# Reordering the engine programs of a gated delta rule stage on one core

## The chip, the cores and the metric

One core of a Trainium2 chip runs the whole program in one launch. The metric is the device time of that launch in microseconds. Five engines work side by side, each through its own list of instructions and in that list's order: TensorE (PE, with its weight loads as PEld), VectorE (DVE), ScalarE (ACT), GpSimd (POOL), and SyncE (SP), which issues most DMAs; GpSimd issues some too. Engines wait for each other through semaphores that count up.

## The reference, cut to what matters

The model has two layers of attention and feed-forward over 16 sequences of 512 tokens and 256 channels. The change lies in the second attention, a gated delta rule with 4 heads, keys of 64 and values of 128:

```python
h = _rmsnorm(_layernorm(x, ln1_g, ln1_b), rms_in_w)
q = _causal_conv_silu(h @ Wq, conv_q_w).reshape(b, t, H, Kd)      # k and v likewise
q, k = _l2norm(q) * Kd ** (-0.5), _l2norm(k)
g = -jnp.exp(A_log) * jax.nn.softplus(h @ Wa + dt_bias)           # decay rates
beta = jax.nn.sigmoid(h @ Wb)

def step(S, inp):
    q_t, k_t, v_t, g_t, b_t = inp
    S = S * jnp.exp(g_t)[..., None, None]
    kv = jnp.einsum('bhk,bhkv->bhv', k_t, S)
    delta = (v_t - kv) * b_t[..., None]
    S = S + k_t[..., :, None] * delta[..., None, :]
    o = jnp.einsum('bhk,bhkv->bhv', q_t, S)
    return (S, o)

o = _rmsnorm(o, o_norm_w) * jax.nn.silu((h @ Wg).reshape(b, t, H, Vd))
x = x + o.reshape(b, t, VAL_DIM) @ Wo
x_out = jax.nn.gelu(_layernorm(x, ln2_g, ln2_b) @ W2 + b2, approximate=False) + x
```

## The kernel before

The function `delta_rule` computes this in chunks of 128 tokens, four to a sequence (t = 0 to 3), one sequence b at a time. Within a chunk the recurrence is turned into the inverse of a triangular 128 by 128 matrix per head. Its diagonal blocks of 16 by 16 leave nAT by DMA, are inverted on GpSimd (`invert_blocks`) and come back by DMA into T, which ScalarE has reset to zero before (`restart`). TensorE, ScalarE and VectorE then merge blocks in three levels, 4, 5 and 6: `first_half` (transposes of T and a product), `half_level` on ScalarE (copies U and Y out of the banks), `second_half` (products) and `merge` on VectorE. Chunks 0 and 1 are pair 0 and are inverted together, then chunks 2 and 3, pair 1.

Each engine has a function `period` that writes out its order of work by hand; one call works on four sequences at once: `here` (b: inversion and the first two chunks of the recurrence), `front` (b + 1: projections, convolution, unit vectors, rates, channel-wise turns), `past` (b - 1: the last two chunks, gate, output and dense layer) and `ln` (b + 2: layer norm); `end` stands for what is left of b - 2. Periods run from b = -2 to 17; those from 1 to 14 have nearly all parts. Nothing but these orders and the semaphores sets when something runs.

Names the steps below need, with the line that the profile shows for them:

- TensorE: `project` (L2337) and `to_tokens` (L2344, transposes that wait for silu) share the two FRONT banks; `rates` (L2352), `reach` (L2429), `channels` (L2372); `chunk(t, 0)` (L2391 and L2395, products with the state S), `chunk(t, 1)` (L2401), `chunk(t, 2)` (L2408, L2412); `spread_rates` (L2420); `key_products` (L2441, L2442); `first_half` (L2457, L2461); `second_half` (L2473, and L2475 at level 6); `turn_o`, `mix_out` (L2489), `turn_n` (L2498), `dense` (L2506), `turn_h` (L2330); `gate` (L2382).
- VectorE: `conv` (L1743), `lengths` (L1752), `unit` (L1760, L1761), `rates` (L1769 to L1785), `keys_beta` (L1790, makes kb), `scan` (L1813), `key_decays` (L1822, makes nAT), `merge` (L1839 at level 6), `chunk(t, 0)` (L1856, R), `chunk(t, 2)` (L1862, S), `bias` (L1902).
- ScalarE: `tap` (L2056), `conv_silu` (L2061), `spread_out` (L2071), `rates` (L2077 to L2084), `channel` (L2090), `decay_keys` (L2097), `squares_qk` (L2102), `gate` (L2120), `chunk(t, 0)` (L2135, QSe), `restart` (L2144), `half_level` (L2150 U, L2152 Y), `gelu` (L2167).

`dense(p, b)` writes half p of the dense layer into the bank SIDE; half 1 waits until `bias(0)` has read half 0. `key_products(0)` writes four banks, SIDE among them, and waits for both scans, for the level 6 merges of the sequence before and for `bias(1)`. `key_products(1)` waits for `merge(6, 0)` and `merge(6, 1)`. The block sends on SP and GpSimd wait for `key_decays`. Two small facts of the helpers:

```python
def done(name, n, ins):            # the engine waits for its own result
    ins.then_inc(s[name], 1)
    wait(name, n)
```

Of the kernel before, what the change touches and what calls it, by code (L numbers as in the profile page):

```python
# [16 lines left out]
P = 128  # L17
# [1330 lines left out]
def delta_rule(nc, x1_rows, slots_out, get_at, weight, ln1_g, ln1_b, rms_w, wq, wk, wv, conv_q, conv_k, conv_v, wa, dt_bias, a_log, wb, wg,  # L1348
               o_norm, wo, ln2_g, ln2_b, w2, b2, x2_rows, hT_rows, blocks_out, blocks_in, x3_wide, fc1, fc2, out_rows):

    with ExitStack() as ctx:
# [126 lines left out]
        with nc.Block() as block:  # L1478
# [197 lines left out]
            def _(dve):  # L1676
# [78 lines left out]
                def unit(b):  # L1755
                    wait, done = waiter(dve, b)
                    link = Chain(dve, qk_step, b)
                    wait("l2r", 1)
                    sq4 = ssq[:].rearrange("p (t a h) -> p t a h", t=TT, a=2)
                    link(ts(sq4[:, :, 0, :], sq4[:, :, 0, :], float(KD) ** -0.5, None, ALU.mult))  # L1760
                    done("qn", 1, tt(qk3, qk3, ssq[:].rearrange("p (t g) -> p t g", t=TT).unsqueeze(3).broadcast_to([P, TT, 2 * DH, KD]), ALU.mult))  # L1761
# [155 lines left out]
                def period(b, u, here=False, front=False, ln=False, past=False, end=False):  # L1917
# [63 lines left out]
                    if front:  # L1981
                        unit(b + 1)
                        rates(0, b + 1)
                        rates(1, b + 1)
                        keys_beta(b + 1)
# [29 lines left out]
                    if ln:  # L2015
                        rms(1, b + 2)
                    if front:
                        scan(0, b + 1)
                        scan(1, b + 1)
                    if past:  # L2020
                        bias(0, b - 1)
# [3 lines left out]
                    if past:  # L2025
                        bias(1, b - 1)
# [5 lines left out]
            def _(act):  # L2032
# [136 lines left out]
                def period(b, u, here=False, front=False, ln=False, past=False, end=False):  # L2169
# [10 lines left out]
                    if past:  # L2180
                        chunk(2, 1, b - 1, w)
                        gate(0, b - 1)
                    if front:
                        conv_silu(0, b + 1)
# [47 lines left out]
                    if past:  # L2232
                        squares(3, b - 1)
                    if front:
                        squares_qk(b + 1)
                        tap(6, b + 1)
                    if here:
                        half_level(6, 0, b)
                        half_level(6, 1, b)
                    if front:  # L2240
                        spread_out(5, b + 1)
# [15 lines left out]
                    if front:  # L2257
                        conv_silu(7, b + 1)
                    if here:
                        chunk(0, 0, b, u)  # L2260
                    if front:
                        spread_out(7, b + 1)
                    if past:
                        turned_o(3, b - 1)
                    if front:
                        rates(0, b + 1, w)
                    if here:
                        chunk(0, 1, b, u)
                        decay_keys(2, b)
                    if front:  # L2270
                        rates(1, b + 1, w)
                    if here:
                        decay_keys(3, b)
                        restart(1, b)
                    if front and here:
                        act.wait_ge(s["ks"], b * TT + 2)
                    if front:
                        channel(0, 0, b + 1, w)
                        channel(0, 1, b + 1, w)
# [458 lines left out]
```

## Time and profile before

| | us |
|---|---|
| time, median of 3 runs | 4360.05 (4355.06 to 4362.02) |
| profiled execution | 4346.4 |
| its span, first to last instruction | 4344.8 |
| TensorE busy in the span | 3884.9 (89%) |
| VectorE, ScalarE, GpSimd busy | 2465.0, 1990.0, 1196.7 |

The profiled execution is one more run, 13.65 us under the median of the others; 1.6 us of it lie outside its span. The delta rule stage runs from about 2050 to 3860 us of the span; ahead of it lie the linear attention, the routing and the experts, behind it the last feed-forward. A row of the timeline shows the start, the duration, the engine and line, the operation with what it writes and reads, how many instructions were merged into it, and in brackets the idle time of the engine ahead of it with what ended it. The granted clock is a share of 2.4 GHz: 1.00 is 2.4, 0.50 is 1.2.

### The profile page before, as it was taken

Reading aid. Unit: us, or ns where it says so; the run is one execution under the profiler, and the core shown is the slowest. Engines: PE = TensorE matmul, PEld = TensorE weight load, DVE = VectorE, ACT = ScalarE, POOL = GpSimd, SP = SyncE. Lnnn points to the kernel's source line nnn. Section 1 sums busy time; section 2 is a strip of 40 time slices with the busy share of each in tenths; the row PEclk is TensorE's granted clock in tenths of the full one; section 3 lists DMA queues with packets and bytes.
Section 4 is the critical chain, followed back from the end, with each engine's and each line's share of the span. In section 5 each row is a group of like instructions: output and inputs, shape, how many; then the busy total and the mean of one; then the engine's idle time right before and its main releaser. Section 6 shows DMA issues by size and latency. Waiting matters only on the chain. (4 is left out here: it accounts for less than half of the span.)

```text
span 4344.8 us, 69246 instructions
## 1 busy us (share of the span) xinstructions
PE 3884.9 (89%) x23860; PEld 2993.3 (69%) x23860; DVE 2465.0 (57%) x5456; ACT 1990.0 (46%) x4069; POOL 1196.7 (28%) x1878
## 2 busy tenths in 40 slices
PE   6788888598999999998489999999999999879998
PEld 3555555367888888887267777777777777656665
DVE  6888888462222222221568888888888887421111
ACT  5666666111211212211357777777777777432221
POOL 0111111101122122121345444455455453200000
PEclk8889989699999999999689999999999999889999
DMA  1011001154555555554211111111111111111111
GB/s 36 30 34 41 31 31 33 39 143 161 189 184 181 191 179 183 189 177 162 62 40 40 45 50 45 50 45 45 49 47 45 45 45 27 56 35 53 54 58 48
DMA packets 199445, 347.09 MB, mean 80 GB/s; under 512 B 75396, under 2 KB 150404, under 8 KB 180996
## 3 DMA queue, kind: packets, MB, share of 16 engines
q1 hardware_dynamic: 169284, 271.16, 19.6%
q0 software_dynamic: 29904, 72.65, 5.7%
q8 instruction: 144, 2.36, 0.2%
q14 instruction: 113, 0.93, 0.1%
HBM read 276.61 MB, written 68.16 MB: 79 GB/s over the span
## 5 line engine op out<-in xcount | busy, mean ns | idle before, releaser
L525 ACT ACTIVATE moe_rel<-moe_fc 128x512 f32<-128x512 f32 x284 | 169.5, 597 | 798.4 <-PE moe_fc L490 798.4
L490 PE MATMUL moe_fc<-moe_xT,moe_win 128*128 128x256 f32 x2272 | 503.7, 380 | 1.5 <-issue 0.8
L501 PE MATMUL moe_o<-moe_wout,moe_hT 128*128 128x256 f32 x2272 | 502.0, 379 | 0.0
L490 PEld LDWEIGHTS moe_fc<-moe_xT,moe_win 128*128 128x128 f32 x2272 | 432.7, 191 | 61.1 <-issue 2.1
L501 PEld LDWEIGHTS moe_o<-moe_wout,moe_hT 128*128 128x128 f32 x2272 | 426.4, 190 | 55.0
L549 DVE TENSOR_TENSOR moe_hT<-moe_rel 128x512 f32<-128x512 f32 x284 | 196.6, 692 | 360.7 <-ACT moe_rel L525 360.7
L1743 DVE SCALAR_TENSOR_TENSOR gdr_y<-gdr_bank,gdr_cw,gdr_y 128x511 f32<-128x511 f32 (+2 forms) x384 | 287.3, 748 | 37.3 <-ACT gdr_y L2056 22.9
L558 DVE COPY moe_osb<-moe_o 128x512 f32<-128x512 f32 x71 | 49.1, 691 | 425.0 <-PE moe_o L501 425.0
L2337 PE MATMUL gdr_bank<-gdr_hT,gdr_wqkv 128*128 128x512 f32 x512 | 258.2, 634 | 13.4 <-ACT gdr_qk L2071 7.8
L1305 PE MATMUL gdr_bank<-gdr_hT,gdr_wqkv 128*128 128x512 f32 x512 | 225.3, 599 | 3.5 <-ACT gdr_hT L1323 3.5
L1338 DVE TENSOR_TENSOR gdr_kb<-gdr_bank,gdr_x 128x512 f32<-128x512 f32 x32 | 20.6, 685 | 366.4 <-PE gdr_bank L1314 366.4
L446 POOL COPY moe_ix<-slot_token 128x2 uint32 (+1 forms) x71 | 12.5, 177 | 667.0 <-DMA slots_out<-moe_osb 481.2
L1305 PEld LDWEIGHTS gdr_bank<-gdr_hT,gdr_wqkv 128*128 128x128 f32 x512 | 98.3, 192 | 121.1 <-issue 120.4
L2461 PE MATMUL gdr_bank<-gdr_T,gdr_nAT 128*128 128x64 f32 (+1 forms) x1536 | 177.6, 260 | 0.0
L2337 PEld LDWEIGHTS gdr_bank<-gdr_hT,gdr_wqkv 128*128 128x128 f32 x512 | 92.4, 196 | 123.4 <-issue 80.0
L2457 PE MATMUL gdr_bank<-gdr_ident,gdr_T 128*128 128x128 f32 x768 | 121.2, 282 | 58.8 <-DMA gdr_T<-blocks_in 38.8
L2461 PEld LDWEIGHTS gdr_bank<-gdr_T,gdr_nAT 128*128 128x128 f32 (+1 forms) x1536 | 165.3, 179 | 10.7 <-issue 10.7
L450 POOL DMA_INDIRECT moe_xin<-token_rows,moe_ix x142 | 137.3, 967 | 82.8 <-POOL moe_ix L446 58.2
L1638 POOL TENSOR_TENSOR gdr_vblk<-gdr_vblk,gdr_tblk 64x14 f32<-64x14 f32 (+6 forms) x448 | 147.5, 329 | 35.1
L2457 PEld LDWEIGHTS gdr_bank<-gdr_ident,gdr_T 128*128 128x128 f32 x768 | 90.0, 146 | 96.6 <-issue 92.4
L2150 ACT COPY gdr_U<-gdr_bank 128x512 f32<-128x512 f32 x192 | 112.4, 585 | 95.8 <-PE gdr_bank L2457 91.5
L1327 ACT ACTIVATE gdr_sq<-gdr_bank 128x512 f32<-128x512 f32 x64 | 38.2, 597 | 257.1 <-PE gdr_bank L1305 257.1
(393 smaller groups left out, 8786.2 us busy)
## 6 DMA issues: line engine op xcount, KB each, us to landing
moe_win<-in_moe_w SPq DMA_DIRECT2D x71, 1024.0 KB, 7.8
moe_wout<-in_moe_w SPq DMA_DIRECT2D x71, 1024.0 KB, 5.2
slots_out<-moe_osb POOLq DMA_DIRECT2D x71, 256.0 KB, 7.5
gdr_fz<-mixed_rows SPq DMA_DIRECT2D x18, 512.0 KB, 3.8
gla_xp<-in_xT_rows SPq DMA_DIRECT2D x16, 512.0 KB, 4.6
gla_xres<-in_x_rows SPq DMA_DIRECT2D x16, 512.0 KB, 3.7
token_rows<-gla_x POOLq DMA_DIRECT2D x16, 512.0 KB, 3.4
rt_W<-in_fc_b SPq DMA_DIRECT2D x32, 256.0 KB, 3.3
```

Of the source, the lines that this page charges most:

```text
L450: nc.gpsimd.indirect_dma_start(xin[t][:], None, x_rows, bass.IndirectOffsetOnAxis(ap=ix[:, t:t + 1], axis=0)).then_inc(x_in, 16)
L490: ins = nc.tensor.matmul(fc_ps[j][:, m % 2, :], win[u][:, c, m * P:(m + 1) * P], xT[:, c, :], start=(c == 0), stop=(c == DT - 1))
L501: ins = nc.tensor.matmul(o_ps[u][:, t, :], hT[u][:, k, t * P:(t + 1) * P], wout[u][:, k, :], start=(k == 0), stop=(k == FT - 1))
L525: nc.scalar.activation(rel[:, j, :, :], fc_ps[j][:], ACT.Relu).then_inc(relu_done, 1)
L549: nc.vector.tensor_tensor(hT[u][:, 2 * j:2 * j + 2, :], rel[:, j, :, :], rel[:, j, :, :], ALU.mult).then_inc(h_ready, 1)
L1305: ins = nc.tensor.matmul(fc_ps[m % 4][:], win[:, c, m * P:(m + 1) * P], xT[:, c, :], start=(c == 0), stop=(c == DT - 1))
L1638: ins = step(vblk[:, m + 1:, 0:m], vblk[:, m + 1:, 0:m], tblk[:, 0:n, 0:m], ALU.add)
L1743: ins = stt(y[:, n % 4, d:L], bank[FRONT[n % 2]][:, 0:L - d], cw[:, n, 3 - d:4 - d], y[:, n % 4, d:L], ALU.mult, ALU.add)
L2150: done("U", n, copy(U[t][:], heads(bank[UT][:])))
L2337: ins = mm(bank[FRONT[n % 2]][:], wqkv[:, c, n * P:(n + 1) * P], hT[:, c, :], start=(c == 0), stop=(c == DT - 1))
L2457: ins = tp(bank[UT][:, h * P:(h + 1) * P], T[:, i, h, :], ident[:])
L2461: ins = mm(bank[YZ[i]][rows_of(lv), h * HP:(h + 1) * HP].rearrange("p (m n) -> p m n", n=half), nAT[:, i, h, rows_of(lv)], first, start=Tr ...
```

## The change

Only orders change; every instruction is the same but for VectorE's `unit`, which is cut into two parts (the scale of the lengths, and the product with the vectors).

- TensorE: `key_products(0, b)` goes ahead of `chunk(2, 0, b - 1)`; `rates(b + 1)` ahead of `to_tokens(7, b + 1)`; at the period's end `dense(1)` and `second_half(6, 3)` go ahead of `turn_h`.
- VectorE: `unit(0)`, `rates(0)`, `unit(1)`, `keys_beta`, `rates(1)` instead of `unit`, `rates(0)`, `rates(1)`, `keys_beta`; `bias(0)` ahead of the scans of pair 0, `bias(1)` ahead of the merges of level 6.
- ScalarE: `conv_silu(0)` ahead of `gate(0)`; `half_level(6, 0)` ahead of `squares_qk` and `half_level(6, 1)` behind it, both ahead of `tap(6)`; `spread_out(7)` and `rates(0)` ahead of `turned_o(3)` and of `chunk(0, 0)`; `restart(1)` from behind `decay_keys(3)` to ahead of `rates(1)`; `decay_keys(2)` behind `rates(1)`; `decay_keys(3)` between the copies `channel(0, 1)` and `channel(0, 2)`.

```diff
@@ -1752,13 +1752,15 @@
                     link(v.tensor_reduce(ssq[:].rearrange("p (t g) -> p t g", t=TT), sq3, AX_X, ALU.add))
                     done("l2v", 1, ts(ssq[:], ssq[:], 1.0, RMS_EPS, ALU.mult, ALU.add))
-                def unit(b):
-                    wait, done = waiter(dve, b)
-                    link = Chain(dve, qk_step, b)
-                    wait("l2r", 1)
-                    sq4 = ssq[:].rearrange("p (t a h) -> p t a h", t=TT, a=2)
-                    link(ts(sq4[:, :, 0, :], sq4[:, :, 0, :], float(KD) ** -0.5, None, ALU.mult))
-                    done("qn", 1, tt(qk3, qk3, ssq[:].rearrange("p (t g) -> p t g", t=TT).unsqueeze(3).broadcast_to([P, TT, 2 * DH, KD]), ALU.mult))
+                def unit(part, b):
+                    wait, done = waiter(dve, b)
+                    if part == 0:
+                        link = Chain(dve, qk_step, b)
+                        wait("l2r", 1)
+                        sq4 = ssq[:].rearrange("p (t a h) -> p t a h", t=TT, a=2)
+                        link(ts(sq4[:, :, 0, :], sq4[:, :, 0, :], float(KD) ** -0.5, None, ALU.mult))
+                    else:
+                        done("qn", 1, tt(qk3, qk3, ssq[:].rearrange("p (t g) -> p t g", t=TT).unsqueeze(3).broadcast_to([P, TT, 2 * DH, KD]), ALU.mult))
                 def rates(part, b):
                     wait, done = waiter(dve, b)
@@ -1979,10 +1981,11 @@
                     if here:
                         chunk(0, 0, b, u)
                     if front:
-                        unit(b + 1)
+                        unit(0, b + 1)
                         rates(0, b + 1)
+                        unit(1, b + 1)
+                        keys_beta(b + 1)
                         rates(1, b + 1)
-                        keys_beta(b + 1)
                     if here:
                         chunk(0, 2, b, u)
                     if past:
@@ -2014,16 +2017,16 @@
                         values_beta(1, b + 1, w)
                     if ln:
                         rms(1, b + 2)
+                    if past:
+                        bias(0, b - 1)
                     if front:
                         scan(0, b + 1)
                         scan(1, b + 1)
                     if past:
-                        bias(0, b - 1)
+                        bias(1, b - 1)
                     if here:
                         merge(6, 2, b)
                         merge(6, 3, b)
-                    if past:
-                        bias(1, b - 1)
                 loop(period)
                 fc_vector(dve)
@@ -2179,9 +2182,11 @@
                         tap(1, b + 1)
                     if past:
                         chunk(2, 1, b - 1, w)
+                    if front:
+                        conv_silu(0, b + 1)
+                    if past:
                         gate(0, b - 1)
                     if front:
-                        conv_silu(0, b + 1)
                         spread_out(0, b + 1)
                     if past:
                         gate(1, b - 1)
@@ -2231,13 +2236,14 @@
                         conv_silu(5, b + 1)
                     if past:
                         squares(3, b - 1)
+                    if here:
+                        half_level(6, 0, b)
                     if front:
                         squares_qk(b + 1)
+                    if here:
+                        half_level(6, 1, b)
+                    if front:
                         tap(6, b + 1)
-                    if here:
-                        half_level(6, 0, b)
-                        half_level(6, 1, b)
-                    if front:
                         spread_out(5, b + 1)
                     if past:
                         for h in range(DH):
@@ -2256,27 +2262,26 @@
                         turned_o(2, b - 1)
                     if front:
                         conv_silu(7, b + 1)
+                        spread_out(7, b + 1)
+                        rates(0, b + 1, w)
+                    if past:
+                        turned_o(3, b - 1)
                     if here:
                         chunk(0, 0, b, u)
-                    if front:
-                        spread_out(7, b + 1)
-                    if past:
-                        turned_o(3, b - 1)
-                    if front:
-                        rates(0, b + 1, w)
-                    if here:
                         chunk(0, 1, b, u)
+                        restart(1, b)
+                    if front:
+                        rates(1, b + 1, w)
+                    if here:
                         decay_keys(2, b)
-                    if front:
-                        rates(1, b + 1, w)
-                    if here:
-                        decay_keys(3, b)
-                        restart(1, b)
                     if front and here:
                         act.wait_ge(s["ks"], b * TT + 2)
                     if front:
                         channel(0, 0, b + 1, w)
                         channel(0, 1, b + 1, w)
+                    if here:
+                        decay_keys(3, b)
+                    if front:
                         channel(0, 2, b + 1, w)
                         channel(1, 0, b + 1, w)
                     if here:
@@ -2511,14 +2516,14 @@
                     w = 1 - u
                     if past and here:
                         pe.wait_ge(s["DT"], b * TT + 2)
-                    if past:
-                        chunk(2, 0, b - 1, w)
                     if here and past:
                         pe.wait_ge(s["Uf"], b * TT)
                     if here and end:
                         pe.wait_ge(s["yb"], (b - 1) * 2)
                     if here:
                         key_products(0, b, u)
+                    if past:
+                        chunk(2, 0, b - 1, w)
                     if front:
                         project(0, b + 1)
                         project(1, b + 1)
@@ -2604,8 +2609,8 @@
                     if past:
                         mix_out(0, b - 1)
                     if front:
+                        rates(b + 1)
                         to_tokens(7, b + 1)
-                        rates(b + 1)
                     if past:
                         mix_out(1, b - 1)
                         mix_out(2, b - 1)
@@ -2660,12 +2665,12 @@
                         second_half(6, 2, b)
                     if ln and front:
                         pe.wait_ge(s["qkT"], (b + 2) * 6)
+                    if past:
+                        dense(1, b - 1)
+                    if here:
+                        second_half(6, 3, b)
                     if ln:
                         turn_h(b + 2)
-                    if here:
-                        second_half(6, 3, b)
-                    if past:
-                        dense(1, b - 1)
                 loop(period)
                 fc_tensor(pe)
```

## Rows read from the trace of the kernel before

**Rows 1.** Busy time by stretch: us, then each engine, TensorE clock, DMA share, GB/s.

```profile
2264.00:3600.00 1336.00, 1247.46 (x8694) 978.93 (x8693) 1104.34 (x2559) 950.97 (x2263) 660.99 (x1174) 1.00 0.17 47
```

**Rows 2.** TensorE's waits, 2467.8 to 3497.4: us in total, times, longest.

```profile
PE gdr_bank L2457 <- DMA gdr_T<-blocks_in: 15.6, 14, 2.2
...
PE gdr_bank L2372 <- DVE gdr_kb L1790: 6.0, 10, 0.7
...
PE gdr_bank L2391 <- DVE gdr_S L1862: 3.1, 10, 0.3
```

**Rows 3.** Timeline of TensorE where one period passes into the next.

```profile
2467.84 1.09 PE L2330 MATMUL gdr_bank<-gdr_ident,gdr_fz 128*128 128x128 f32 x8
...
2469.91 1.99 PE L2506 MATMUL gdr_bank<-gdr_w,gdr_h2T 128*128 128x256 f32 x8 [0.36 <-DVE gdr_x L1902]
...
2471.74 1.03 PE L2391 MATMUL gdr_bank<-gdr_S,gdr_XT 128*128 128x256 f32 x4
...
2473.56 0.50 PE L2441 MATMUL gdr_bank<-gdr_XT 64*128 64x128 f32 x4
```

**Rows 4.** Timeline of VectorE, the same place and a little later.

```profile
2466.64 2.48 DVE L1813 TENSOR_TENSOR_SCAN gdr_DT<-gdr_bank,gdr_id 128x512 f32<-128x512 f32 x2
...
2482.66 1.43 DVE L1862 SCALAR_TENSOR_TENSOR gdr_S<-gdr_S,gdr_gam,gdr_bank 64x128 f32<-64x128 f32 x4 [0.99 <-PE gdr_bank L2408]
```

**Rows 5.** Timeline of ScalarE, the same place.

```profile
2473.72 1.14 ACT L2135 ACTIVATE gdr_QSe<-gdr_bank,gdr_gam 128x128 f32<-128x128 f32 x4 [2.88 <-PE gdr_bank L2395]
...
2477.72 0.69 ACT L2056 ACTIVATE gdr_y<-gdr_bank,gdr_cw 128x512 f32<-128x512 f32 x1 [0.49 <-PE gdr_bank L2337]
```

**Rows 6.** Timeline of TensorE at first_half(4,0), first_half(4,3) and a later first_half(4,2).

```profile
2500.39 0.63 PE L2457 MATMUL gdr_bank<-gdr_ident,gdr_T 128*128 128x128 f32 x4 [0.57 <-DMA gdr_T<-blocks_in]
...
2553.60 0.63 PE L2457 MATMUL gdr_bank<-gdr_ident,gdr_T 128*128 128x128 f32 x4 [0.61 <-ACT gdr_U L2150]
...
2656.13 0.63 PE L2457 MATMUL gdr_bank<-gdr_ident,gdr_T 128*128 128x128 f32 x4 [2.19 <-DMA gdr_T<-blocks_in]
```

**Rows 7.** Timeline of ScalarE around level 6 of pair 0.

```profile
2516.24 1.91 ACT L2102 ACTIVATE gdr_sq<-gdr_qk 128x2048 f32<-128x2048 f32 x1
...
2518.90 0.58 ACT L2150 COPY gdr_U<-gdr_bank 128x512 f32<-128x512 f32 x1
...
2519.52 0.37 ACT L2152 COPY gdr_Y<-gdr_bank 64x256 f32<-64x256 f32 x1
```

**Rows 8.** Timeline of TensorE, the same place.

```profile
2519.63 0.63 PE L2457 MATMUL gdr_bank<-gdr_ident,gdr_T 128*128 128x128 f32 x4 [0.88 <-ACT gdr_U L2150]
...
2522.73 0.50 PE L2441 MATMUL gdr_bank<-gdr_XT 64*128 64x128 f32 x4 [0.20 <-DVE gdr_U L1839]
```

**Rows 9.** Timeline of VectorE, the same place.

```profile
2518.25 2.29 DVE L1752 TENSOR_REDUCE gdr_ssq<-gdr_sq 128x32 f32<-128x2048 f32 x1 [0.51 <-ACT gdr_sq L2102]
...
2520.79 1.22 DVE L1813 TENSOR_TENSOR_SCAN gdr_DT<-gdr_bank,gdr_id 128x512 f32<-128x512 f32 x1
...
2522.17 0.88 DVE L1839 COPY gdr_U<-gdr_bank 64x256 f32<-64x256 f32 x2 [0.15 <-PE gdr_bank L2475]
```

**Rows 10.** Timeline of TensorE at rates.

```profile
2533.75 1.85 PE L2352 MATMUL gdr_bank<-gdr_wab,gdr_hT 128*128 128x8 f32 x16
```

**Rows 11.** Timeline of VectorE at the second part of rates.

```profile
2539.76 0.17 DVE L1774 TENSOR_SCALAR gdr_zr<-gdr_sp 128x16 f32<-128x16 f32 x1 [3.46 <-ACT gdr_sp L2079]
```

**Rows 12.** Timeline of ScalarE at decay_keys(3) and half_level(4,2).

```profile
2544.13 1.07 ACT L2097 ACTIVATE gdr_kd<-gdr_kc,gdr_DT 128x64 f32<-128x64 f32 x4
...
2552.87 0.58 ACT L2150 COPY gdr_U<-gdr_bank 128x512 f32<-128x512 f32 x1
```

**Rows 13.** Timeline of TensorE in the last period that has chunk(2,1).

```profile
3709.56 1.32 PE L2401 MATMUL gdr_bank<-gdr_R,gdr_U 128*128 128x128 f32 x8 [2.17 <-DVE gdr_R L1856]
```

**Rows 14.** Busy time by stretch, columns as in Rows 1, late in the stage.

```profile
3710.40:3713.80 3.40, 3.23 (x7) 1.35 (x5) 0.59 (x2) 0.58 (x1) 0.00 (x0) 0.50 0.10 10
...
3778.60:3795.70 17.10, 16.44 (x81) 16.03 (x82) 3.46 (x9) 4.23 (x8) 0.00 (x0) 0.50 0.21 62
```

More of the change, by code:

```diff
@@ L2233, in period @@
                         squares(3, b - 1)
+                    if here:
+                        half_level(6, 0, b)
                     if front:
                         squares_qk(b + 1)
-                        tap(6, b + 1)
                     if here:
-                        half_level(6, 0, b)
                         half_level(6, 1, b)
                     if front:
+                        tap(6, b + 1)
                         spread_out(5, b + 1)
@@ L2258, in period @@
                         conv_silu(7, b + 1)
+                        spread_out(7, b + 1)
+                        rates(0, b + 1, w)
+                    if past:
+                        turned_o(3, b - 1)
                     if here:
                         chunk(0, 0, b, u)
-                    if front:
-                        spread_out(7, b + 1)
-                    if past:
-                        turned_o(3, b - 1)
-                    if front:
-                        rates(0, b + 1, w)
-                    if here:
                         chunk(0, 1, b, u)
-                        decay_keys(2, b)
+                        restart(1, b)
                     if front:
@@ L2272, in period @@
                     if here:
-                        decay_keys(3, b)
-                        restart(1, b)
+                        decay_keys(2, b)
                     if front and here:
```

## The prediction

> **What bounds the kernel now.** Only the delta rule stage is touched, some 1800 us at the end of the span, and only the order of work on four engines. I first read busy time by stretch. From 2264 to 3600 us, where one batch follows another evenly, TensorE is busy 1247 of 1336 us at a granted clock of 1.00, VectorE 1104, ScalarE 951 [rows 1]. So TensorE's program sets the pace and only its holes can be won or lost. The starts of equal instructions put a period at 101.98 to 104.06 us, 102.9 in the mean of ten. Next I read TensorE's waits in those ten periods [rows 2]: the inverted diagonal blocks arriving in T (15.6 us), kb (6.0), the state S (3.1). With U copies, silu and channel copies, some of which stand in rows below, its holes are about 7 us a period. Last I read the timelines of one period, 2467.84 to 2569.83, to see who is late for whom. All times below lie in it, and "after" times are the same durations put in the new order.
>
> **Part 1: dense(1), second_half(6,3), turn_h, and key_products(0) ahead of chunk(2,0).** Today turn_h starts at 2467.84, and dense(1) waits 0.36 us for bias(0), which stands behind two scans of 2.48 us that end at 2469.12 [rows 3, 4]. With bias(0) first it is done by about 2467.3, dense(1) starts at 2467.84, second_half(6,3) at 2469.7, turn_h at 2470.3. VectorE then does the scans until 2469.85, bias(1) until 2470.6 and the two merges until 2471.5; key_products(0) waits for them 0.3 us and starts near 2471.6 instead of 2473.56, chunk(2,0), 1.82 long (2471.74 to 2473.56), at 2473.7 instead of 2471.74 [rows 3]. For TensorE this is -0.1 us: the wait moves. For the inversion it is -1.9 us, as the block sends follow the key products.
> What is queued behind: the QSe copy on ScalarE waits for chunk(2,0) and would start near 2475.6 instead of 2473.72; with the gelu behind it, it takes 3.5 us (2473.72 to 2477.72 less 0.49 idle), so tap(0) starts near 2479.2, 1.5 late, and conv(0) ends 0.65 late [rows 5]. VectorE then waits 0.99 us for chunk(2,2) today [rows 4], so this costs nothing. conv_silu(0) ahead of gate(0) gives back about 0.2 us at the first transposes; the gate products behind them wait for the later gate copy, which leaves 0.1.
> On SP's queue the store of hT and the next load of fz come some 2 us later, and the block sends, 2 us earlier, are issued right behind them, so they share the rings. I keep 1 to 1.9 us of the gain. The wait for the first pair's blocks, 0.57 here and up to 1.0 in nine of ten periods [rows 6], goes; first_half(4,1) then waits for ScalarE's U copy, so some 0.5 remains.
>
> **Part 2: half_level(6,0) ahead of squares_qk.** Today squares_qk runs 1.91 us from 2516.24, and the U copy behind it at 2518.90 (0.58, and a 0.37 half-bank copy) holds up first_half(6,1) by 0.88 [rows 7, 8]. After, U and Y come at 2516.2 to 2517.2 and first_half(6,1) starts 1.0 to 1.5 sooner. But squares_qk ends at 2519.1 instead of 2518.15, and VectorE, in unchanged order, is waiting for it: lengths (2.29, already 0.51 idle before it), scan(2) of 1.22 that starts 0.25 behind it, then merge(6,0), half of 0.88 [rows 9]. scan(2) ends at 2522.9 instead of 2522.01, merge(6,0), which today waits 0.15 for TensorE, at 2523.4, and key_products(1) starts at 2523.5 instead of 2522.73: **+0.8 us**, where the edit meant to win 0.9. TensorE is finished 1.0 to 1.5 us sooner and waits 0.8 longer, so the 0.20 us hole ahead of key_products(1) [rows 8] grows to **2.0 to 2.5 us**. Everything VectorE does next (key_decays(1), conv(6), conv(7)) is 0.8 later, and TensorE, waiting for silu(6), too.
>
> **Part 3: rates and unit vectors.** rates(b+1) on TensorE no longer waits behind to_tokens(7), but its products (1.85 us [rows 10]) now stand ahead of to_tokens(7), whose copy spread_out(7) stands ahead of sigmoid and exp on ScalarE; these end 0.6 later. VectorE's chain of small steps, which waits 3.46 us for exp, starts at 2540.4 instead of 2539.76 [rows 11]. kb runs in that gap instead of behind the chain, so TensorE's 0.59 wait for kb and 0.31 for S go [rows 2]. turned_o(3), now behind exp, makes mix_out(3) wait about 0.4. Together chunk(1,0) starts where it does today: the 0.8 of part 2 is won back on TensorE. The block sends of the second pair are not: nAT is 0.8 later and its chain starts there.
>
> **Part 4: resets and decay_keys.** The resets of T move ahead of rates(1), 2.6 us sooner in ScalarE's order whatever "later" is to mean; nothing is lost by that, and a gain could only come through T, whose late arrivals the waits put down to the DMA and not to ScalarE [rows 2], so I cost it at 0. decay_keys(3), 1.07 us at 2544.13 in an idle stretch, moves between the channel copies where ScalarE is full; U of half_level(4,2) goes from 2552.87 to 2553.8 [rows 12], and first_half(4,3), already 0.61 us late for it [rows 6], starts **0.9 later**. Where the second pair's blocks arrive late (five of ten periods, 1.3 to 2.19 us [rows 6]), they set this point instead, and by part 2 they come 0.8 later, less the 0.4 by which a late first pair delays such a period today: +0.4.
>
> **Sum.** A period ends 0.9 later in the one half, 0.4 in the other, less some 0.2 as the first pair no longer delays the former: +0.5 us, bounds -0.4 (part 4 hidden, T early) to +1.2. Fourteen periods have all parts: **+7 us** (-6 to +17). To this comes the clock.
>
> **The clock.** Between 2264 and 3600 it is never lowered; the longest hole there is 2.19 us [rows 1, 6]. A hole of 2.17 us ahead of 3709.56 [rows 13] ended with the granted clock at 0.50 (1.2 GHz) from 3710.4 for 3.4 us; a longer one, ahead of 3779, with 17.1 us at 0.50 [rows 14]. So of two holes of this length one cost the full 2.4 GHz. The change puts a 2.0 to 2.5 us hole into each period; I take a fall in half of fourteen. A fall of 3.4 us costs between 0 (key products already through) and 1.7 us, 0.85 in the middle: 7 x 0.85 = +6 us. The second pair's holes grow from 2.19 by up to 0.6, and one fall there costs up to 17.1/2 = 8.5 us; I take half of one: +4 or 5. Together **+18 us**: from the profiled 4346.4 to 4364. That execution is 13.7 under the median of the runs shown (4360.05), so on the median 4378.
> The Trainium skill, page "TensorE: Matmul & The Clock Gate", section "HAM oscillation — how this bites in real kernels", warns only of idle gaps longer than these; by it there is no fall and the time is that of the first rival. The row at 3709.56 speaks against it.
>
> **Rivals.** *The clock holds* (0.28): the shifts of parts 1 to 4 alone, +7, 4367. For it: 2.19 us at 2656 left the clock alone; against it: 2.17 at 3709 did not. *Faster* (0.17): the late squares don't decide. Were squares(3) on ScalarE 0.8 us sooner (it follows the silu of conv(5), which VectorE ends late), lengths would start at 2518.4, key_products(1) would lie where it does today, and the 0.36, 0.57, 0.59 and 0.31 us waits would be won against 0.9 lost in half the periods: about -1 us a period, -14, 4346. Against it: VectorE is busy without a pause up to there, so nothing moves squares(3) by more than 0.1. *Slower, worse* (part of the forecast's case): three falls behind the second pair's blocks: 7 + 6 + 3 x 8.5 = +39, 4399.
>
> **How the numbers follow.** Forecast slower, 4378, chance 0.55. About 0.2%, 9 us, is what a measurement of this kernel can tell from no change; +7 alone is inside it. The range goes from -6 (lower bound of the sum, clock held) to +40 (falls in all periods and two or three behind T): 4354 to 4400.
>
> **What would show it.** In the profile after: key_products(1) waiting 2 to 2.5 us for VectorE's U; no wait of first_half(6,1) for U; TensorE's waits for kb, S and the first T gone or small; 0.50 stretches between 2264 and 3600. I am wrong if key_products(1) waits under 1 us, or if key_products(0) being 2 us sooner shortens the period itself.

## The result, and the profile after

The changed kernel takes 4382.09 us in the median of five runs (4380.34 to 4393.84), the kernel before 4355.06 (4352.33 to 4362.02) in five runs beside it: a ratio of 1.0062, with a 95% interval of 1.0043 to 1.008. It is slower, by 27 us. The profiled execution of after took 4393.84 us (its span is 4392.2), one of the two longest of the five. Against before's profiled span it is 47.4 us longer, so differences of the two traces are larger than those of the medians; where that matters it is said.

First the stretch from 2264 to 3600 us again. The columns are those of [rows 1].

```profile
2264.00:3600.00 1336.00, 1240.40 (x8412) 974.63 (x8412) 1074.15 (x2483) 921.95 (x2196) 644.25 (x1137) 0.97 0.17 46
```

The granted clock is 0.97 where it was 1.00, and TensorE got through 8412 instructions where it got through 8694 [rows 1]. Now TensorE's waits in 2267 to 3600 us (us in total, times, longest).

```profile
PE gdr_bank L2446 <- DVE gdr_U L1841: 29.9, 13, 2.4
PE gdr_bank L2462 <- DMA gdr_T<-blocks_in: 17.4, 16, 2.8
...
PE gdr_bank L2462 <- ACT gdr_U L2153: 9.4, 22, 1.2
...
PE gdr_bank L2494 <- ACT gdr_y L2160: 3.6, 12, 0.3
```

L2446 is `key_products` (L2441 before), L2462 `first_half` (L2457). The waits for kb and S of [rows 2] are gone. In their place stands the wait for VectorE's U, once a period and 2.2 to 2.4 us long. Who makes it is read in three timelines of one period, ScalarE, VectorE and TensorE.

```profile
2421.43 0.59 ACT L2153 COPY gdr_U<-gdr_bank 128x512 f32<-128x512 f32 x1
2422.04 0.37 ACT L2155 COPY gdr_Y<-gdr_bank 64x256 f32<-64x256 f32 x1
2422.44 1.91 ACT L2105 ACTIVATE gdr_sq<-gdr_qk 128x2048 f32<-128x2048 f32 x1
```

```profile
2424.45 2.29 DVE L1752 TENSOR_REDUCE gdr_ssq<-gdr_sq 128x32 f32<-128x2048 f32 x1 [1.52 <-ACT gdr_sq L2105]
...
2426.99 1.23 DVE L1815 TENSOR_TENSOR_SCAN gdr_DT<-gdr_bank,gdr_id 128x512 f32<-128x512 f32 x1
2428.25 0.87 DVE L1841 COPY gdr_U<-gdr_bank 64x256 f32<-64x256 f32 x2
```

```profile
2425.31 1.15 PE L2480 MATMUL gdr_bank<-gdr_U,gdr_Y 128*64 128x64 f32 x16
2428.81 0.50 PE L2446 MATMUL gdr_bank<-gdr_XT 64*128 64x128 f32 x4 [2.36 <-DVE gdr_U L1841]
...
2431.53 2.94 PE L2342 MATMUL gdr_bank<-gdr_hT,gdr_wqkv 128*128 128x512 f32 x4
```

The U and Y copies now come first, so `squares_qk` ends 1 us later; VectorE, which was idle 0.51 us before `lengths` [rows 9], is idle 1.52; scan and merge follow, and `key_products(1)` waits 2.36 instead of 0.20 us [rows 8]. The clock around that hole, and around one at `first_half(4, 2)`, in stretches as in [rows 1]:

```profile
2427.00:2430.10 3.10, 1.29 (x21) 1.32 (x23) 3.00 (x4) 3.04 (x11) 3.07 (x1) 1.00 0.00 0
2430.10:2433.50 3.40, 3.40 (x18) 2.14 (x15) 2.75 (x8) 1.81 (x6) 3.09 (x3) 0.50 0.02 2
2433.50:2437.00 3.50, 3.50 (x20) 2.77 (x19) 3.36 (x6) 0.95 (x2) 0.90 (x2) 1.00 0.22 26
2664.50:2669.00 4.50, 1.70 (x15) 1.64 (x16) 1.72 (x3) 2.32 (x6) 2.64 (x4) 1.00 0.11 6
2669.00:2682.70 13.70, 13.70 (x70) 13.25 (x69) 5.27 (x13) 6.41 (x17) 1.98 (x6) 0.50 0.12 39
2682.70:2686.00 3.30, 3.30 (x32) 3.13 (x32) 1.34 (x6) 0.91 (x2) 2.55 (x3) 1.00 0.30 79
```

```profile
2667.30 0.63 PE L2462 MATMUL gdr_bank<-gdr_ident,gdr_T 128*128 128x128 f32 x4 [2.84 <-DMA gdr_T<-blocks_in]
2669.38 1.81 PE L2466 MATMUL gdr_bank<-gdr_T,gdr_nAT 128*128 128x64 f32 x8
```

The granted clock falls 1.3 us after the end of the first hole and 1.7 us after that of the second, to 1.2 GHz: for 3.4 us in the first case and for 13.7 us in the second, although TensorE is busy 3.40 of 3.40 and 13.70 of 13.70 us. Such a stretch at 0.50 is called a fall below, a short one (3.4 us) or a long one. From 2321 to 3700 us there are fourteen holes ahead of `key_products(1)`, 2.18 to 2.43 us long; a stretch of 3.4 us at 0.50 follows eight of them. Three holes ahead of `first_half(4, 2)` (2.84, 2.54 and 2.25 us) come with 13.7, 13.7 and 17.1 us (the last begins while TensorE still waits).

**Where the 47.4 us of the profiled executions are.** The starts of `lengths` (L1752) on VectorE cut both spans into periods; beside each stands how much of it ran at 0.50. The line as both traces give it (before, then after), with the first and the last start:

```profile
L1752 DVE TENSOR_REDUCE gdr_ssq<-gdr_sq x16: 2285/2286/2287, 2125.5 to 3648.1; 128x32 f32<-128x2048 f32 x16
L1752 DVE TENSOR_REDUCE gdr_ssq<-gdr_sq x16: 2285/2286/2286, 2125.6 to 3696.8; 128x32 f32<-128x2048 f32 x16
```

| periods | before, us | after, us | difference |
|---|---|---|---|
| first two | 187.1 (59.1 at 0.50) | 194.0 (72.3) | +6.9 |
| next twelve, mean | 102.93 (0 at 0.50 in all) | 106.11 | 12 x 3.18 = +38.2 |
| ... two of these without a fall | | 102.98 | |
| ... seven with one of 3.4 us | | 104.79 | |
| ... three with 13.7 to 17.1 us | | 111.27 | |
| the last | 100.32 (0) | 103.80 (3.4) | +3.5 |
| up to the end | 696.7 | 695.4 | -1.3 |

A fall of 3.4 us so costs 104.79 - 102.98 = 1.8 us, and there are eight: 14.4 us. (Two of the seven also wait 1.33 and 1.34 us for T, and the two without a fall don't wait as long; by the other five the price is 1.7.) A period with a long one is 8.3 us longer. Of that some 1.1 are the late blocks themselves: before's six periods in which TensorE waits at least 1.2 us for T last 103.50 in the mean, its six others 102.36. So a long fall costs about 7.2 us, and there are three: 21.6. Some 11 us are left for the rest: 6.9 in the first two periods, which have 13 us more at 0.50, 5.7 in the thirteen that follow, 0.44 each, and -1.3 behind them.

**The same for the medians.** Each execution has its mean granted clock, and so its time at 1.2 GHz: span x (1 - clock) x 2, if a fall is always to 0.50. In the 95 executions of the kernel before that stood beside the experiments below this time is 488 us in the mean and goes from 460 to 525; a straight line through them has a slope of 0.43 us of execution for each us at 1.2 GHz (correlation 0.94, 2.4 us of scatter about it). That line splits each kernel's distance from before into a part of the clock and a rest. The distances are between means of all executions, each kernel against the executions of before in its own session; for after the time is that against the five beside it, and the clock that against the 95. The products that some experiments add count in the rest.

| kernel (executions) | distance, us | us more at 1.2 GHz | clock's part | rest |
|---|---|---|---|---|
| after (5) | +29.5 | +45 | +19.5 | +10 |
| e1, part 2 undone (6) | +16.5 | +44.5 | +19 | -2.5 |
| e2, part 2 alone (11) | +19.5 | +19.5 | +8.5 | +11 |
| e3, after with products in one hole (6) | +28.5 | +33 | +14 | +14.5 |
| e4, in both holes (12) | +11.5 | -30.5 | -13 | +24.5 |
| e5, part 3 alone (12) | +12 | +39 | +17 | -5 |
| e6, part 1 alone (12) | -2.5 | -1.5 | -0.5 | -2 |
| e7, in both holes, fewer (11) | +7.5 | -14 | -6 | +13.5 |
| e8, part 2 undone, one product (7) | -17.5 | -28.5 | -12 | -5.5 |
| e9, e8 with `decay_keys(3)` back (12) | -2.5 | +13 | +5.5 | -8 |
| e10, before with one product (11) | +3 | -9.5 | -4 | +7 |
| e11, e9 with more in the last period (8) | -9 | -12.5 | -5 | -4 |
| e12, e11 with two products (12) | -13.5 | -33 | -14 | +1 |

So by this line about two thirds of after's loss are the clock and one third is order. The split is a fit, not a measurement of either part.

### The profile page after: what moved, and what is told of

It is laid out like the page before. It is cut to its first block and busy times, and to the rows that moved or that the text cites. A ratio compares the mean times of both kernels' runs of the same rounds, so it can differ in the third digit from the quotient of the medians.

```text
span 4392.2 us, 69244 instructions
## 1 busy us (share of the span) xinstructions
PE 3921.6 (89%) x23860; PEld 3027.5 (69%) x23860; DVE 2467.0 (56%) x5456; ACT 1990.0 (45%) x4069; POOL 1194.4 (27%) x1878
## 3 DMA queue, kind: packets, MB, share of 16 engines
q8 instruction: 144, 2.36, 0.2%
## 5 line engine op out<-in xcount | busy, mean ns | idle before, releaser
L446 POOL COPY moe_ix<-slot_token 128x2 uint32 (+1 forms) x71 | 12.5, 177 | 655.9 <-DMA slots_out<-moe_osb 470.1
L2466 PEld LDWEIGHTS gdr_bank<-gdr_T,gdr_nAT 128*128 128x128 f32 (+1 forms) x1536 | 174.8, 187 | 10.7 <-issue 10.7
L2462 PE MATMUL gdr_bank<-gdr_ident,gdr_T 128*128 128x128 f32 x768 | 126.1, 290 | 49.6 <-DMA gdr_T<-blocks_in 37.7
L1327 ACT ACTIVATE gdr_sq<-gdr_bank 128x512 f32<-128x512 f32 x64 | 38.2, 597 | 257.2 <-PE gdr_bank L1305 257.2
L726 POOL TENSOR_TENSOR gla_rstd<-gla_var,gla_mhalf 128x32 f32<-128x32 f32 x16 | 88.2, 5515 | 242.9 <-DVE gla_var L850 242.9
```

Of the source, the lines that this page charges most:

```text
L2462: ins = tp(bank[UT][:, h * P:(h + 1) * P], T[:, i, h, :], ident[:])
L2466: ins = mm(bank[YZ[i]][rows_of(lv), h * HP:(h + 1) * HP].rearrange("p (m n) -> p m n", n=half), nAT[:, i, h, rows_of(lv)], first, start=Tr ...
```

## The experiments

All added products go into a bank whose next use overwrites them; they are extra work, and nothing of the computation is left out. Each session ran the kernel before on the same chip. Periods are the twelve between the starts of `lengths`, those with a fall left out; an early one is one in which no wait for T reaches 1.2 us, a late one the others (before: 102.36 and 103.50).

**e1: part 2 undone.** After, with ScalarE's order of before around `squares_qk`.

```diff
-half_level(6, 0, b)
 squares_qk(b + 1)
-half_level(6, 1, b)
 tap(6, b + 1)
+half_level(6, 0, b)
+half_level(6, 1, b)
```

> The changed kernel with one edit undone: squares_qk and tap(6) stand ahead of half_level(6,0) and half_level(6,1) again. Theory H (the late squares make the 2.2 to 2.4 us hole ahead of key_products(1), and the hole lowers TensorE's clock): the hole shrinks to under 0.6 us, no 3.4 us stretch at 0.50 is left between 2264 and 3600, a period without a fall goes from 102.95 to about 102.1 (key products 0.8 sooner), and the time to 4340 to 4352, under the kernel before (4355). Rival R (the other edits, above all decay_keys(3) among the channel copies and the later blocks of the second pair, make the loss): still 4370 or more, with long stretches at 0.50 behind first_half(4,2).

Measured: 4375.76 us, before 4359.15, ratio 1.0040 [1.0025, 1.0056]. TensorE's waits from 2264 to 3600 us:

```profile
PE gdr_bank L2461 <- DMA gdr_T<-blocks_in: 19.8, 19, 3.2
...
PE gdr_bank L2445 <- DVE gdr_U L1841: 3.1, 13, 0.6
```

The hole ahead of `key_products(1)` and all short falls are gone, and the eight periods without a fall are 102.34 us, as before's early ones and near the 102.1 that the theory of the hole asked. But the time is the one that its rival gave (4370 or more): the wait for T has grown to 3.2 us at its longest, and four falls of 13.7 to 17.1 us stand behind such waits of 2.30 to 3.17 us. So the hole makes the short falls; it isn't the whole loss.

**e2: part 2 alone.** Before, with the opposite edit of e1.

> The kernel before with that one edit alone. Theory H: key_products(1) starts 0.8 later, the hole ahead of it grows from 0.2 to about 1.8 us, a period to about 103.7 without a fall; the hole is under those that lowered the clock in the changed kernel (2.18 and more), so falls are few: 4364 to 4375. Rival R: within 4 us of the kernel before (4355), since TensorE wins as much at first_half(6,1) as it waits ahead of key_products(1).

Measured: 4382.51 us, before 4359.15, ratio 1.0043 [1.0029, 1.0057]; of the two periods without a fall the early one is 103.11 us, 0.75 longer than before's, the late one 104.28, 0.78 longer (0.8 was predicted for this part). There are nine short falls and three long ones. TensorE's waits:

```profile
PE gdr_bank L2442 <- DVE gdr_U L1839: 28.6, 13, 2.4
PE gdr_bank L2458 <- DMA gdr_T<-blocks_in: 22.6, 22, 2.5
```

This one edit brings most of the loss of the whole change (a ratio of 1.0043, that of after is 1.0062). The time is above what was expected: the hole came to 2.18 to 2.42 us where 1.8 was expected, so short falls weren't few, and the three long ones come on top.

**e3 and e4: the holes filled.** After, with three products (128x128 by 128x512) ahead of `key_products(1)`; e4 has two more ahead of `first_half(4, 2)`.

```diff
 second_half(6, 1, b)
+for _ in range(3):
+    mm(bank[UT][:], wqkv[:, 0, 0:P], wqkv[:, 0, 0:512], start=True, stop=True)
 key_products(1, b, u)
```

> The changed kernel with three more products (128 by 128 by 512, 0.5 to 0.7 us each) on TensorE ahead of key_products(1), into a bank that the key products overwrite: nothing starts earlier, only the hole is filled. Theory H: the hole falls under 0.8 us, no stretch at 0.50 begins there, and the time goes down by what these falls cost, some 9 times 1.8 = 16 us, to 4362 to 4370; long stretches behind first_half(4,2) stay. Rival L (VectorE's lateness, not the clock, is what costs): 4382 or more.

> As the run before it, with two such products ahead of first_half(4,2) too, where TensorE waits for the second pair's blocks. Theory H: no stretch at 0.50 between 2264 and 3600 at all; the path alone is left, which by the periods without a fall in the changed kernel (102.94 and 103.03 against 102.9) is 0 to 2 us over the kernel before, plus up to 0.6 us a period where the blocks come early and the two products delay: 4355 to 4364. Rival L: 4382 or more.

Measured: e3 4389.55 us, ratio 1.0062 [1.0046, 1.0078]; e4 4371.44, ratio 1.0024 [1.0013, 1.0035]; before 4359.15. In e3 the short falls are gone, but three products are too many (103.46 us a period without a fall, in after 102.98), and falls behind T remain, two in the twelve periods. Its time is the one expected if VectorE's lateness, and not the clock, is what costs; by itself it doesn't part the two, since what the products cost hides what they win. In e4 there is no fall in the stretch:

```profile
2264.00:3600.00 1336.00, 1284.34 (x8663) 985.47 (x8663) 1092.05 (x2530) 937.78 (x2224) 660.85 (x1173) 1.00 0.17 46
```

Its twelve periods, though, are 104.36 us, 1.4 more than before's 102.93: the five products put TensorE behind the work that they should only have bridged, and the time lies between what the two theories gave (4355 to 4364, 4382 or more). The expectation reckoned with 0.5 to 0.7 us for a product; by the groups of instructions of e3 the 48 take 45.5 us, 0.95 each, so three are 2.85 us in holes of 2.18 to 2.43 (two instructions to a product; busy time, mean ns of one):

```profile
L2597 PE MATMUL gdr_bank<-gdr_wqkv 128*128 128x512 f32 x96 | 45.5, 610 | 0.0
```

**e7: filled with less.** After, with two products ahead of `key_products(1)` and one ahead of `first_half(4, 2)`.

> The changed kernel with two products ahead of key_products(1) and one ahead of first_half(4,2). The runs with three and two had over-filled: their periods without a fall were 0.5 and 1.4 longer than the changed kernel's 102.98. Theory H (holes lower the clock, the clock is what costs): holes under 0.8 and 1.9 us, no fall or one between 2264 and 3600, periods of 103.0 to 103.5, and the time 4360 to 4368. Rival L (lateness, not the clock): 4380 or more.

Measured: 4364.90 us, before 4358.40, ratio 1.0021 [1.0009, 1.0033]. The order is that of after, there is more work, and the loss is 6.5 us instead of 27, although two falls are left in its trace from 2264 to 3600 us (13.7 us behind a wait for T of 3.97 us, 10.2 behind one of 1.57). So the clock, and not the order alone, made most of the loss.

**e5: part 3 alone** (before, with the new order of rates, unit vectors and kb on TensorE, VectorE and ScalarE; resets and `decay_keys` as before).

> The kernel before with part 3 alone (rates ahead of to_tokens(7) on TensorE, the decay rates between the unit vectors' parts on VectorE, spread_out(7) and rates(0) ahead on ScalarE). Theory H2 (a long fall comes when TensorE stands ready at first_half(4,2) long before the second pair's blocks; what makes TensorE earlier and the blocks not, lengthens that hole): TensorE loses its waits for kb and S, arrives 0.3 to 0.8 us sooner, the hole ahead of first_half(4,2) exceeds 2.2 us in some periods, two to four falls of 13 to 17 us, a period without a fall 102.4 to 102.7, and the time 4365 to 4380. Rival R2 (the rates are harmless and the long falls of the other runs come from decay_keys(3) or the earlier key products): no more long falls than before, 4350 to 4357.

Measured: 4370.51 us, before 4358.40, ratio 1.0028 [1.0015, 1.0041]. The eight periods without a fall are 102.00, 0.36 us shorter than before's early ones (the four of them that are early too 101.86, 0.50 shorter), and yet the kernel is slower by 12 us. First TensorE's wait for T from 2264 to 3600 us, in before and in e5, then the timeline of one such wait, then the clock behind it:

```profile
PE gdr_bank L2457 <- DMA gdr_T<-blocks_in: 19.2, 19, 2.2
PE gdr_bank L2457 <- DMA gdr_T<-blocks_in: 32.6, 26, 3.4
```

```profile
2658.64 0.63 PE L2457 MATMUL gdr_bank<-gdr_ident,gdr_T 128*128 128x128 f32 x4 [3.35 <-DMA gdr_T<-blocks_in]
```

```profile
2659.80:2673.50 13.70, 13.70 (x70) 13.25 (x69) 5.28 (x13) 6.11 (x17) 1.51 (x5) 0.50 0.16 39
```

TensorE reaches `first_half` sooner and the blocks don't come as much sooner: its wait for T is 32.6 us in this stretch where before's is 19.2, about 1 us more in each of 13 periods, and the hole of 2.19 us [rows 6] becomes 3.35. In this execution four holes, 2.53 to 3.40 us, are followed by 13.7, 13.7, 13.7 and 10.2 us at 0.50.

**e6: part 1 alone** (before, with key products, dense layer, bias and silu in the new order).

> The kernel before with part 1 alone (dense(1), bias and key_products(0) sooner, conv_silu(0) ahead of gate(0)). Theory H2: the wait for the first pair's blocks goes, a period without a fall comes to 102.4 to 102.6; TensorE and VectorE move together, so the hole ahead of first_half(4,2) stays under 2.2 and falls stay as rare as before: 4350 to 4358. Rival R2: long falls here, 4365 or more.

Measured: 4357.74 us, before 4358.40, ratio 0.9991 [0.9978, 1.0003]; early periods 102.24, late ones 103.36, 0.12 and 0.14 less than before's. No difference in time. Its trace has a long fall too, 13.7 us behind a wait for T of 2.24 us, where before's had none behind 2.19, and a short one at 3476.9 with no hole over 0.67 us near it.

**e8: one product in the hole behind T.** e1 with one product ahead of `first_half(4, 2)`: parts 1, 3 and 4, without part 2.

```diff
+for _ in range(1):
+    mm(bank[UT][:], wqkv[:, 0, 0:P], wqkv[:, 0, 0:512], start=True, stop=True)
 first_half(4, 2, b)
```

> The changed kernel with squares_qk first (as e1_squares_first) and one product ahead of first_half(4,2). Theory H and H2: the holes there, 2.3 to 3.2 us in that run, shrink by the 0.9 us of a product, so one long fall at most is left; periods of 102.4 to 102.9 (the 102.34 of that run and up to 0.5 where the blocks are early): 4352 to 4362, level with the kernel before or better. Rival R2: as e1_squares_first, 4370 or more.

Measured: 4340.07 us (4331.13 to 4352.63), before 4358.40, ratio 0.9957 [0.9941, 0.9973]: faster than the kernel before, and so than after (1.0062). First TensorE's wait for T from 2264 to 3600 us, then the stretch, then one period's timeline of TensorE at the product:

```profile
PE gdr_bank L2461 <- DMA gdr_T<-blocks_in: 12.6, 12, 1.9
```

```profile
2264.00:3600.00 1336.00, 1261.17 (x8708) 984.81 (x8708) 1102.62 (x2559) 951.04 (x2266) 659.59 (x1172) 1.00 0.18 46
```

```profile
2653.33 1.02 PE L2641 MATMUL gdr_bank<-gdr_wqkv 128*128 128x512 f32 x2
2656.28 0.63 PE L2461 MATMUL gdr_bank<-gdr_ident,gdr_T 128*128 128x128 f32 x4 [1.93 <-DMA gdr_T<-blocks_in]
```

Against e1 one product a period, about 1 us (2653.33 in TensorE's timeline), which mends nothing but the length of a hole, is worth some 35 us: e1 is 16.6 above the kernel before of its session, e8 18.3 below that of its own. The four long falls are gone; one of 3.4 us is left.

**e9: `decay_keys(3)` back** behind `decay_keys(2)` in e8, as in before.

> e8_first_fill with decay_keys(3) back behind decay_keys(2), ahead of the channel copies. If the move of decay_keys(3) costs what the prediction said (0.9 us at first_half(4,3) in periods where the second pair's blocks are early, nothing where they are late): a period without a fall goes from 102.74 to 102.2 to 102.5, some 5 us in all, 4332 to 4340. Rival (ScalarE has slack there): within 3 us of e8_first_fill (4340). TensorE is no earlier at first_half(4,2) than there, so falls stay rare.

Measured: 4351.59 us, before 4352.34, ratio 0.9992 [0.9981, 1.0003]. The early periods are 101.78 us, in e8 102.47: 0.7 shorter, of part 4's 0.9. But the time expected wasn't reached. The wait for T, in the same view:

```profile
PE gdr_bank L2460 <- DMA gdr_T<-blocks_in: 14.7, 15, 2.5
```

Three falls of 13.7 us are back with it. Two stand behind holes of 2.50 us, so the shorter path pays for a longer hole, as in e5; the third stands behind one of 1.67 us, while e8 bore 1.91 and 1.93 without a fall.

**e10: the product alone.** Before, with e8's product.

> The kernel before with one product ahead of first_half(4,2). Its runs spread from 4344 to 4374; if this spread is falls of the clock behind late blocks, which its trace shows just missed at a hole of 2.19 us, the product takes them away: 4342 to 4352 with a spread under 15 us. Rival (the spread has another source): median and spread as before, 4355 to 4362 with the product's cost.

Measured: 4357.20 us, before 4352.34, ratio 1.0011 [0.9999, 1.0022]. No gain: by the line above the clock gives back 4 us and the product costs 7. The spread, 14.5 us in 11 executions, is under the 15 that were expected, but before's 24.6 are of 26, and that doesn't part the two theories. In three periods of its trace TensorE waits 2.32, 2.33 and 2.60 us for the first pair's blocks, ahead of `first_half(4, 0)`, where before's longest such wait in these periods is 1.0, and a short fall stands behind two of them. One of them, and the stretch behind it:

```profile
3017.44 0.63 PE L2457 MATMUL gdr_bank<-gdr_ident,gdr_T 128*128 128x128 f32 x4 [2.33 <-DMA gdr_T<-blocks_in]
```

```profile
3018.70:3022.10 3.40, 3.40 (x20) 2.95 (x20) 2.46 (x8) 0.42 (x2) 1.12 (x1) 0.50 0.02 7
```

**e11 and e12: more products in e9.** e11 has nine in the last period (the next batch's work is missing there), e12 also two instead of one in the others.

```diff
-for _ in range(1):
+for _ in range(2 if front else 9):
```

> e9_keys_back with nine products instead of one in the last period, where TensorE waits some 9 us for the blocks and the clock then stays at 0.50 for 10 to 14 us. If the clock is what costs there: 4 to 7 us less than e9_keys_back. Rival (that stretch waits for ScalarE and VectorE anyway): no difference over 2 us.

> e11_last_fill with two products instead of one ahead of first_half(4,2) in all other periods. e9_keys_back and e11_last_fill had periods of 101.9 to 102.0 without a fall, yet holes of 2.3 to 2.5 us there and two or three falls of 13.7 us. If these falls are what separates them from e8_first_fill: holes under 1.7, no fall or one between 2264 and 3600, periods of 102.2 to 102.6, and a ratio to the kernel before of 0.992 to 0.996. Rival (the second product delays TensorE by its full 0.9 us in every period): periods of 102.8 or more and a ratio of 0.998 or more.

Measured: e11 4343.46 us, before 4352.34, ratio 0.9980 [0.9966, 0.9994]; e12 4341.36, before 4354.78, ratio 0.9970 [0.9956, 0.9984]. e11 is 8.1 us under e9 (4 to 7 were expected). Its trace shows 3.2 of them behind the last start of `lengths` (690.3 against 693.5 us, with 16 us less at 0.50); it also has one long fall fewer from 2264 to 3600 us, in periods that this edit doesn't touch. e12 has no fall from 2264 to 3600 us and no wait for T over 1.63 us. Its ratio lies between what the two theories gave: the clock holds, and the second product takes back part of what the shorter order wins (early periods of 102.27, against 101.78 in e9). Its interval and e8's overlap; which is faster stays open.

## Why the prediction came out as it did

Direction, place and mechanism were right: slower, by a hole of over 2 us ahead of `key_products(1)` and the clock that falls behind it. Forecast were 4378 against 4360.05, a ratio of 1.0041; measured is 1.0062. In microseconds the forecast was +18 and the result is +27; that 4378 and 4382 lie so close is in part luck, as the kernel before came down to 4355.06 with two more runs. What was mis-sized is the clock: the price of the short falls and the number of the long ones. Point by point:

- **Part 1.** Right. TensorE's timeline where the periods meet:

```profile
2372.92 1.99 PE L2511 MATMUL gdr_bank<-gdr_w,gdr_h2T 128*128 128x256 f32 x8
2375.45 1.09 PE L2335 MATMUL gdr_bank<-gdr_ident,gdr_fz 128*128 128x128 f32 x8
2376.72 0.50 PE L2446 MATMUL gdr_bank<-gdr_XT 64*128 64x128 f32 x4 [0.17 <-issue]
```

  `key_products(0)` starts 3.80 us behind the start of this block (5.72 before [rows 3]; 3.76 forecast). By e6 it is worth nothing in time, as costed.
- **Part 2.** Right: hole 2.18 to 2.43 us (2.0 to 2.5 forecast), +0.75 and +0.78 us a period in e2 (+0.8).
- **Part 3.** Its waits went as forecast: kb and S are gone, and `mix_out(3)` (L2494) waits 0.3 us (0.4). The prediction had "the 0.8 of part 2 is won back". In e5 only 0.36 to 0.50 of it is seen in the periods, as some 1 us a period goes into longer waits for T. That TensorE comes to `first_half` earlier and the blocks don't was left out.
- **Part 4.** About right for `decay_keys(3)`: 0.7 us by e9 where T is early (0.9). The resets, costed at 0, were not tried by themselves.
- **The sum of the order.** After's two periods without a fall, both early, are 102.98 us, +0.62 (the prediction had +0.9 for such periods, +0.5 for the mean of all, and +7 us in the sum). Over the executions the rest beside the clock is +10 us, in the profiled one +11, with the start of the stage in both. By the prices above it is 0.44 us in each of the thirteen periods behind the first two, close to the +0.5; what the prediction didn't cost are the first two (+6.9). All of it is inside its bounds (-6 to +17).
- **The short falls.** Their number was right (half of fourteen; eight). Their price was mis-sized: 1.7 to 1.8 us and not 0.85, at the upper bound of 1.7. The middle was taken because key products that are already through lose nothing, but `project` behind them loses too: its row at 2431.53 above takes 2.94 us, and at full clock

```profile
2380.61 1.88 PE L2342 MATMUL gdr_bank<-gdr_hT,gdr_wqkv 128*128 128x512 f32 x4
```

  Nothing in the period gives the time back. 14 us instead of 6.
- **The long falls.** Mis-sized in number: half of one was taken, three are in the profiled execution, at some 7.2 us each (8.5 forecast). Three of the five executions, the median among them, are some 13 us shorter than it, so they may have one or two fewer; there is no trace of them. The prediction saw the holes grow by up to 0.6 us (2.19 to 2.84: right) and then took half of one fall, by a row of before in which 2.19 us had cost nothing.
- **The rivals.** That the clock holds (4367) fell with the trace. Its size, +7, is near e7's +6.5 with the holes filled, but there the products cost time and two falls are left, so the match proves little. The Trainium skill, page "TensorE: Matmul & The Clock Gate", section "HAM oscillation — how this bites in real kernels", warns only of longer idle gaps, and these traces don't agree: holes of 2.18 us are followed by 0.50. The row that spoke against it [rows 13] was the right one to follow. The faster rival fell as well: the squares do decide, as the hole is there in after and gone in e1. The case with three long falls (4399) is that of the profiled execution (4393.84), not that of the median.

**Still open.** Holes of the same length came out differently: behind those of 2.18 us at 2321.9, 2849.9 and 3170.9 the clock fell, behind those at 2955.3 and 3275.7 it didn't, and what else decides wasn't found. Nor is a longer hole always the one that costs: three of 2.37 us ahead of `key_products(1)` in after were not followed by a fall, while e2 has one of 1.40 us ahead of `first_half(4, 2)` with 13.6 us at 0.50 behind it:

```profile
3516.39 0.63 PE L2458 MATMUL gdr_bank<-gdr_ident,gdr_T 128*128 128x128 f32 x4 [1.40 <-DMA gdr_T<-blocks_in]
```

```profile
3518.20:3531.80 13.60, 13.60 (x69) 13.15 (x68) 5.29 (x13) 6.31 (x17) 2.02 (x6) 0.50 0.11 39
```

Why the second pair's blocks arrive later in some periods than in others was argued from the queues and not tried. How part 1 and part 2 change the first two periods (+6.9 us here) was not taken apart.

## What to carry to other kernels

Where one engine is busy over nine tenths of the time, look at its longest single hole and at the clock behind it, not only at the sum of its holes: here an order with shorter periods (e5) lost 12 us, since it made one hole longer. A removed wait comes back at the next transfer that is no earlier than it was, so ask of each gain which arrival it will now run into; and ask of a step put ahead of another who is already idle for the one put back (here VectorE, 0.51 us, at `lengths`). If the arrival can't be made sooner, a little extra work in the hole may pay, but no more than fits: one product a period won some 35 us over e1, five cost e4 1.4 us in each.

## What the runs showed of the hardware

How long TensorE stayed at 1.2 GHz after a hole differed from place to place, though in the stretches shown it was busy all the time. Behind `key_products(1)`, where 512-column products follow, the clock was back after 3.4 us in all eight cases. Behind `first_half(4, 2)`, where 64-column products and 128-column transposes follow, it stayed at 0.50 for 13.7 to 17.1 us in after (13.70 us busy of the 13.70 shown); behind `first_half(4, 0)`, in e8 and e10, for 3.4 us. In after that makes a hole ahead of `first_half(4, 2)` four times as dear (7.2 against 1.8 us) as one of about the same length ahead of `key_products(1)`. No run exchanged what follows a hole, so what makes the difference isn't shown.

The run-to-run spread of the kernel before goes with the same clock: its 95 executions lie within 32 us, and their times follow their time at 1.2 GHz (correlation 0.94, in each session alike). Where in the program that time differs from one execution to the next was not traced.
